# Attention to feed-forward on one core: where sums, clips, bias rows and the first tile's normalisation stand

## What was changed

Six things change at the seam.

- In tiles 14 and 15 VectorE takes the softmax sums ahead of both clips; in tiles 4 to 13 the first clip stays ahead of the sum.
- The normalisation of tile 0 (`x_norm(0)`), its integers (`x_integers(0)`) and its inverse rows on GpSimd go from tile 15 to tile 14, behind that tile's sums, clip and multiply.
- The bias work goes a tile later: `bias_part(0)` from tile 13 to 14, `bias_rest(0)` from tile 14 to the end of 15, `bias_part(1)` from inside tile 15 to behind the loop.
- On ScalarE the second rounding of tile 14 (`tern(14, 1)`) goes to tile 15, behind the high parts and ahead of the exponential; that of tile 15 goes behind the last high parts, and the table load for Silu behind it.
- The values of the feed-forward use `B23` for the first half and `B45` for the second instead of the reverse, so that the first bias rows wait for the last low parts (`a_pTl`), and the second half for the last addition (`a_x1`).
- The wait of TensorE for the last turned weight units goes from ahead of the feed-forward to behind the first bias rows.

```diff
--- before.py
+++ after.py
@@ -460,9 +460,9 @@
                     pool.wait_ge(u_gam, NM)
                     pool.memset(xqr[:, :, D:D + P], 0.0).then_inc(f_r0, 1)
                     pool.wait_ge(f_r0, 1)
-                if t == NT - 1:
+                attend(t, t % 2)
+                if t == NT - 2:
                     inverse_rows(0, 0, 0)
-                attend(t, t % 2)
 
             def add_outcome(t):
 
@@ -658,6 +658,8 @@
                     sums(t, s)
                 if t:
                     prob_high(t - 1, 1 - s)
+                if t == NT - 1:
+                    tern(t - 1, 1)
                 act.wait_ge(a_sub, t + 1)
                 act.activation(prob[:, s, :], prob[:, s, :], ACT.Exp, scale=scl[:, 2:3]).then_inc(a_exp, 1)
                 if t == 0:
@@ -666,23 +668,25 @@
                     normal(t + 2, s)
                     if t:
                         x_part(t + 2)
-                if t == NT - 1:
-                    x_integers(0, 0, 0)
-                    bias_part(1)
                 if t == 0:
                     sums(0, 0)
+                if t == NT - 2:
+                    bias_part(0)
                 if t >= TB:
                     tern(t, 0)
-                    tern(t, 1)
-                if t == NT - 3:
-                    bias_part(0)
+                    if t < NT - 2:
+                        tern(t, 1)
+                if t == NT - 2:
+                    x_integers(0, 0, 0)
 
             v_high_part(NJ - 2, 0)
             v_high_part(NJ - 2, 1)
             for t in range(NT):
                 attend(t, t % 2)
+            bias_part(1)
+            prob_high(NT - 1, 1)
+            tern(NT - 1, 1)
             act.activation(spare_act[:, :], ones[:, 0:1], ACT.Silu)
-            prob_high(NT - 1, 1)
             x_integers(1, 1, 0)
 
             def outcome_of(t, s):
@@ -952,7 +956,7 @@
                 attend(t, t % 2)
 
             def val_bank(c):
-                return (B45[c % 2], B23[:, c % 2, :])[c // 2]
+                return (B23[:, c % 2, :], B45[c % 2])[c // 2]
 
             def bias_rows(t, s, h, i):
 
@@ -961,13 +965,13 @@
                     pe.wait_ge(l_xT[s], 16 * (i + 1))
                 if first:
                     pe.wait_ge(s_brow, 1)
-                    pe.wait_ge(a_x1, NT)
+                    pe.wait_ge(a_pTl, 2 * NT)
                 else:
                     pe.wait_ge(f_silu, NC * t + 2 * h)
                     if old(t, 1):
                         pe.wait_ge(f_h, NC * t - NC + 2 * h + 2)
                     else:
-                        pe.wait_ge(a_pTl, 2 * NT)
+                        pe.wait_ge(a_x1, NT)
                 for g in range(4):
                     bank = B01[:, g, :] if g < 2 else val_bank(2 * h + g - 2)
                     rows = slice(32 * g, 32 * g + 32)
@@ -986,6 +990,9 @@
             def gate_val(t, s, h, i):
 
                 bias_rows(t, s, h, i)
+                if not old(t, 1) and h == 0:
+                    for k in range(2):
+                        pe.wait_ge(l_t[k], 16 * (NT - TB))
                 if old(t, 1) or h:
                     for c in range(2 * h, 2 * h + 2):
                         product(s, c, B01[:, c % 2, :], wgT).then_inc(f_g, 1)
@@ -1020,8 +1027,6 @@
             for c in range(2):
                 product(0, c, B01[:, c, :], wgT, first=True)
             mix(NT - 1, 1, B - 1)
-            for i in range(2):
-                pe.wait_ge(l_t[i], 16 * (NT - TB))
             for t in range(4):
                 forward(t, t % 2, t // 2)
             pairs(pe, 4, NT - 4, forward)
@@ -1247,10 +1252,7 @@
                                   smax[:, s, :].unsqueeze(2).to_broadcast((P, H, L)), ALU.subtract).then_inc(a_sub, 1)
                 if t:
                     prob_low(t - 1, 1 - s)
-                if t == NT - 1:
-                    for part in range(5):
-                        x_norm(0, 0, part)
-                if t >= TB:
+                if TB <= t < NT - 2:
                     clip(t, 0)
                 dve.wait_ge(a_exp, t + 1)
                 dve.tensor_reduce(ssum[:, s, :], p, X, ALU.add).then_inc(a_sum, 1)
@@ -1262,9 +1264,14 @@
                     v_low_part(NJ - 1, 0)
                 if 0 < t < NT - 2:
                     x_part_low(t + 2)
+                if t >= NT - 2:
+                    clip(t, 0)
+                if t == NT - 2:
+                    for part in range(5):
+                        x_norm(0, 0, part)
                 if t >= TB:
                     clip(t, 1)
-                if t == NT - 2:
+                if t == NT - 1:
                     bias_rest(0)
             def bias_rest(n):
 
@@ -1312,7 +1319,7 @@
                     dve.wait_ge(f_hq, 2 * t - 2)
                 dve.wait_ge(f_silu, NC * t + c + 1)
                 dve.wait_ge(f_v, NC * t + c + 1)
-                bank = (B45[c % 2], B23[:, c % 2, :])[c // 2]
+                bank = (B23[:, c % 2, :], B45[c % 2])[c // 2]
                 dve.scalar_tensor_tensor(out=hid[:, s, 512 * c:512 * c + 512], in0=bank, scalar=unscale[:, s, 1:2],
                                          in1=gate[:, 2 * s + c // 2, 512 * (c % 2):512 * (c % 2) + 512],
                                          op0=ALU.mult, op1=ALU.mult).then_inc(f_h, 1)
```

## What the kernel has to compute

```python
# x: (4, 512, 512), ctx: (4, 64, 128), f32
x = x + tanh(g_xattn) * xattn(layernorm(x), ctx, ...)      # 16 heads, 64 context rows, softmax over them
x = x + tanh(g_ffn) * ffn(layernorm(x), ...)

def bit_linear(x, w, b):                                   # hidden 2048, model 512
    scale_x = 127.0 / clip(max(abs(x), axis=-1), 1e-5)
    x_dq = clip(round(x * scale_x), -128, 127) / scale_x   # 8-bit integers per row
    gamma_w = clip(mean(abs(w)), 1e-5)
    w_dq = clip(round(w / gamma_w), -1, 1) * gamma_w       # ternary weights
    return x_dq @ w_dq.T + b

def ffn(x): return bit_linear(silu(bit_linear(x, gate_w, gate_b)) * bit_linear(x, val_w, val_b), out_w, out_b)
```

## Where the time went without the edit

| what | us |
| --- | --- |
| time, median of 3 runs (lowest, highest) | 483.12 (483.02, 483.29) |
| time of the profiled execution | 483.14 |
| its span | 481.4 |
| TensorE busy (matmuls) | 463.8 (96%) |
| VectorE busy | 394.8 (82%) |
| ScalarE busy | 299.5 (62%) |
| TensorE, holes at the seam: before the turning of tile 14, the turning of tile 15, the mix of tile 15, the first bias rows | 0.99, 0.89, 1.64, 0.94 |
| VectorE, normalisation of tile 0 (L1198 to L1210) in tile 15 | 280.63 to 282.85 |
| the seam, from the scores of tile 14 to the first bias rows | 262 to 298.5 |

### Profiler output for the unedited kernel

One profiled execution on the slowest core, in us unless ns is written; L12 is line 12 of the kernel. 1 busy time (PEld: TensorE's weight loads), 2 busy tenths in 40 slices (PEclk: granted clock), 3 DMA queues, 4 the chain that ended last, 5 costly groups with the idle time before them and its releaser, 6 DMA issues.

```text
span 481.4 us, 7129 instructions
## 1 busy us (share of the span) xinstructions
PE 463.8 (96%) x2358; PEld 229.3 (48%) x2358; DVE 394.8 (82%) x730; ACT 299.5 (62%) x429; POOL 123.4 (26%) x183
## 2 busy tenths in 40 slices
PE   7997999999899999999999997999999999999996
PEld 6776784433444444544544443444444444444442
DVE  2388687656968999999999997999998989888783
ACT  3665997655755888888867863544555544555440
POOL 0000000002322222233332231234544444443510
PEclk9999999999999999999999999999999999999999
DMA  8997000057657999999979952142443344433424
GB/s 258 336 391 304 1 0 1 0 177 273 187 195 188 245 261 236 296 233 241 226 161 216 213 117 63 36 81 57 94 102 79 80 94 91 93 82 80 101 67 109
DMA packets 120381, 73.00 MB, mean 152 GB/s; under 512 B 96160, under 2 KB 102816, under 8 KB 119840
## 3 DMA queue, kind: packets, MB, share of 16 engines
q1 hardware_dynamic: 119520, 72.31, 59.0%
q10 hardware_dynamic: 832, 0.33, 0.3%
HBM read 45.61 MB, written 4.19 MB: 103 GB/s over the span
## 4 chain that ended last, share of the span: by engine, by line
PE 59%; DVE 23%; ACT 11%; issue 4%; DMA 2%; POOL 1%; ACTq 0%; DVEq 0%; POOLq 0%
PE B L982 23%; PE B L1004 10%; DVE RA L1171 7%; PE B L866 5%; PE B L835 4%; ACT RA L603 4%; PE B L893 3%; PE B L921 3%; DVE ssum L1256 3%; DVE RA L1163 3%; ACT RA L610 2%; PE B L974 2%; PE B L777 1%; PE B L758 1%; PE B L820 1%
## 5 line engine op out<-in xcount | busy, mean ns | idle before, releaser
L982 PE MATMUL B<-GA,RA 128*128 128x512 bf16 x512 | 116.2, 380 | 0.0
L893 PE MATMUL B<-GA,RA 128*128 128x512 f16 x384 | 86.2, 379 | 1.1 <-DVE RA L1246 1.1
L921 PE MATMUL B<-VA,RA 128*128 128x512 f16 x384 | 85.3, 379 | 1.6 <-DVE RA L1163 1.6
L982 PEld LDWEIGHTS B<-GA,RA 128*128 128x128 bf16 x512 | 47.5, 98 | 59.9 <-issue 7.3
L707 ACT ACTIVATE GA<-B,unscale 128x512 f32<-128x512 f32 x64 | 43.2, 686 | 35.9 <-PE B L982 31.1
L1004 PE MATMUL B<-VA 128*128 128x512 bf16 x256 | 59.8, 379 | 1.1 <-DMA VA<-VA 1.1
L893 PEld LDWEIGHTS B<-GA,RA 128*128 128x128 f16 x384 | 37.1, 98 | 48.2 <-issue 5.0
L921 PEld LDWEIGHTS B<-VA,RA 128*128 128x128 f16 x384 | 37.5, 98 | 45.0 <-issue 2.1
L1316 DVE SCALAR_TENSOR_TENSOR VA<-B,unscale,GA 128x512 f32<-128x512 f32 x64 | 47.0, 746 | 13.3 <-PE B L982 10.8
L435 POOL TENSOR_TENSOR RA<-RA,rsum 128x1024 f32<-128x1024 f32 x16 | 36.2, 2262 | 78.6 <-DVE rsum L1260 78.6
L1004 PEld LDWEIGHTS B<-VA 128*128 128x128 bf16 x256 | 25.0, 98 | 31.6 <-DVE XA L1364 1.6
(11 more groups left out here) (138 smaller groups left out, 689.9 us busy)
## 6 DMA issues: line engine op xcount, KB each, us to landing
RA<-L_ffn_gate_w SPq DMA_DIRECT2D x16, 512.0 KB, 4.5
RA<-L_ffn_out_w SPq DMA_DIRECT2D x16, 512.0 KB, 5.2
RA<-L_ffn_val_w SPq DMA_DIRECT2D x16, 512.0 KB, 5.6
VA<-L_xattn_Wq SPq DMA_DIRECT2D x4, 1024.0 KB, 12.6
XA<-L_xattn_Wo SPq DMA_DIRECT2D x4, 1024.0 KB, 13.7
XA<-x SPq DMA_DIRECT2D x4, 1024.0 KB, 10.1
out<-XA SPq DMA_DIRECT2D x16, 256.0 KB, 2.2
VA<-L_xattn_w_kc_q SPq DMA_DIRECT2D x4, 384.0 KB, 5.2
```

What stands on the lines that cost most here:

```text
L893: mm = pe.matmul(B01[:, half, :], xnT[:, s, xp, m, :], GA[:, gp, m, b, 512 * half:512 * half + 512], start=(n == 0), stop=(n == 3 * DM - 1))
L921: mm = pe.matmul(B45[s][:, :], probT[:, s, pp, j, :], VA[:, b, vp, j, :], start=(j == 0 and n == 0), stop=(j == NJ - 1 and n == 2))
L982: mm = pe.matmul(bank, xqT[:, s, m, :], w[:, c // 2, 2 * (c % 2):2 * (c % 2) + 2, :, m, :], start=(first and m == 0), stop=(not first and ...
```

## A guess before measuring

TensorE works almost gapless from about 300 us, so only the seam's holes (4.5 us) can be won. With the last mix as gate, 0.4 us there plus 0.94 us behind gives about 1.3 us: 481.8 us, range 480.3 to 483.4.

## On the chip

The edit hardly moved the run time (-0.25%).

The changed kernel took 481.85 us (median; 481.45 to 482.51) against 483.22 us (482.55 to 483.46) for the kernel before: a ratio of 0.9975, 95% interval 0.9966 to 0.9984. That is 1.4 us, 0.3% less. The profiled execution took 482.51 us, the longest of its runs, with a span of 480.7 us against 481.4 us.

The account below looks back on a forecast made before the run.

Parts of the forecast that it names:

- a last mix of the attention 0.4 us earlier: At the seam's gate: the last mix was expected near 291.8 us instead of 292.18 us, a gain of 0.4 us.
- a hole of 0.94 us gone behind it: Before the first bias rows: value rows write banks needing only probability parts, so this fourth hole goes, counted as 0.94 us.
- The holes before the two turnings: TensorE's waits for GpSimd before transposing probabilities in tiles 14 and 15, 0.99 and 0.89 us: both were to go.
- a new one came before the mix of tile 14: Tile 14's low parts slip about 1 us while TensorE arrives 1 us earlier, opening a new hole of about 1.1 us.
- the sums' order: Tile 14's 0.81 us clip leaves the softmax sum's path; sums first in tile 15 should remove the second hole, 0.89 us.
- the cause that the prediction named: In tile 14, VectorE has tile 0's normalisation, 2.2 us by the table, beside GpSimd's multiply; the low parts slip.
- The way to a slower kernel: Tile 15's second weight unit loads late, sliding its steps 2 us; last mix 294 us, time near 484.1; slower chance 0.11.

## Review

### Why the time was as predicted, and where the sum was wrong

The forecast was 481.8 us, and 481.85 us was measured. The sum had two terms, a last mix of the attention 0.4 us earlier and a hole of 0.94 us gone behind it. Both were wrong in size, and the errors cancelled: that the total came out within 0.05 us is luck.

**The main cause is Silu's table load.** Silu is the function of the feed-forward's gates, and its first use brings the instruction ACT_TABLE_LOAD with it; a small activation ahead of the gates makes that first use. In the kernel before, ScalarE loaded the table so (1.28 us and the small activation of 0.20 us) between its last roundings and the high parts of tile 15, while TensorE waited for the low parts made from them (a hole of 1.65 us). Moving only the load behind those high parts made the kernel before take 481.92 us where it took 483.38 us beside it, as much as the whole change gave; in the trace this one move brought 1.29 of the 1.42 us that the whole change brings by the first bias rows of tile 2. Moving only the load back in the changed kernel put it at 483.0 us or more. In that trace the last mix came 0.82 us later, and 0.36 us of its gain remained, so up to 0.6 us may belong to the rest of the change when the load stands in the chain. The Trainium skill, page "ScalarE: Activation LUTs", section "What ACT_TABLE_LOAD costs", gives about 1283 ns for the load, and the trace agrees with 1.28 us. The about 1380 ns that it adds for draining the engine were not seen here: the roundings ended at 288.71 us and the high parts began at 290.13 us, 1.42 us for load and small activation together.

**The last mix was expected 0.4 us earlier; it came 1.18 us earlier. This is the step that failed.** The prediction argued from the bias work and never priced the table load, though the diff moves it. The changed kernel's trace has the mix at 291.88 us where 291.8 was forecast, which looks exact. But the scores of tile 15 start 0.88 us later in that trace than in the one of before, for reasons ahead of the change. Counted from those scores the mix moved from 23.13 to 21.95 us. What it did price is visible too: VectorE's bias remainder (1.28 us from 289.25 us) stands ahead of the last low parts, which start 1.33 us behind the high parts, where it was 0.62 us in the kernel before. That took back some of what the load gave.

**The 0.94 us hole before the first bias rows was counted in full; it was worth 0.25 us.** The hole did go, as the value rows no longer wait for the addition of tile 15. But that wait hid another. From this addition to tile 2 VectorE has no idle time worth the name (statistics of tile 3, products of gate and value, integers of tile 0's hidden row), ScalarE's gates wait for it, and TensorE meets them at the bias rows of tile 2 of the feed-forward. There the hole grew from 0.18 to 0.94 us. With the banks swapped back, the first hole was 0.94 and the second 0.18 us again, and tile 2 came 0.25 us later. With 1 us of tile 3's statistics moved ahead of the addition, out of VectorE's chain, the second hole shrank to 0.18 us, tile 2 came 0.74 us earlier, and the time was 481.31 us. So 0.4 + 0.94 = 1.3 us was forecast, and 1.18 + 0.24 = 1.42 us happened.

**The holes before the two turnings went, as forecast, and a new one came before the mix of tile 14, as forecast: 0.81 us where 1.1 us was expected.** The two holes gain nothing for the time by themselves: with only the table load moved in the kernel before, both stayed (1.00 and 0.89 us) and the time was as short. What TensorE wins there it waits for later, since the last mix is set by VectorE and ScalarE. Nor did the sums' order close them as the prediction had it: with the clips back ahead of the sums, 0.26 us returned before the turning of tile 14 and nothing before that of tile 15, so the rest is due to the other moves at the seam; which of them was not tried. The new hole has the cause that the prediction named, a VectorE step beside GpSimd's multiply. The first step of tile 0's normalisation started 0.55 us behind the start of that multiply and took 2.12 us instead of 0.54 us. With this one step ahead of the sum it took 0.54 us, the reduction behind it ran beside the multiply and was not stretched (0.68 us), the last mix came 1.38 us earlier, and the kernel took 480.47 us. With the clips ahead of the sums again it took 480.60 us. Sums first, taken alone, thus cost the changed kernel 1.3 us (1.19 us at tile 2 by the trace), by where it put that step. The Trainium skill, page "SBUF — State Buffer", section "Who interferes with whom", has the rule: the two engines share a pair of ports as an exclusive lock, held by whoever starts first; instructions like this step can take it, reductions never do. The trace agrees in both orders: 0.54 us when the step started 0.17 us ahead of the multiply, 2.12 us when behind it.

**The way to a slower kernel did not happen.** There a late load of tile 15's second weight unit was to slide everything by 2 us. Its clip ran without a wait for the load in the changed kernel; it took 2.39 us instead of 0.81 us beside GpSimd's multiply, and the last mix came 1.18 us earlier, not 2 us later.

What was only argued: of the changes other than the table load only the bank order and the place of the clips were tried by themselves, so the share of the bias work is read from the trace alone. How much of the forward chain on VectorE a further change could move was not tried beyond the statistics. Eight of the nine traces start the scores of tile 15 between 268.98 and 270.23 us; the ninth, at 271.67 us, had a dip of the clock at 48 us. Why the holes ahead of the seam, which wait for a DMA and for GpSimd, differ from trace to trace was not looked into.

### What to carry to other kernels

Before a hole of TensorE is counted as a gain, look for the next point at which it meets the same slower engine: a wait that is removed is worth only what the chain behind it moves. Price every instruction that a change moves on an engine which another waits for, a table load too; here that single line brought 1.29 of 1.42 us. And where GpSimd works beside a full VectorE, put reductions into its time and keep scaling and clipping steps between SBUF tiles out of it: one such step in the wrong place cost 1.3 us. A kernel with the change and that step moved was faster than the change itself (480.47 against 481.85 us). Compare traces from a common event close to the change, not from the start of the span.

### What the runs showed of the hardware that was not expected

With the table load back in the chain of the changed kernel, a hole of 2.43 us before the last mix was followed by a dip of the granted TensorE clock in the profiled execution: 0.50 from 292 to 294 us and 0.67 from 294 to 296 us, so half of the full 2.4 GHz for a while, and 1.69 us more for the same 24 matmuls. Six more of the eleven executions had the same mean clock of 0.996 and were as slow; that their dip stood in the same place is likely, and not shown. The hole of 1.65 us in the same place of the kernel before was followed by none: the granted clock of its trace stayed at 1.00 from 286 to 298 us. A wait of 0.8 us more on the path could thus cost 2.5 us.

The same was seen in one other place. In the profiled execution of the kernel with one step of the normalisation moved, TensorE waited 2.45 us for a load from 44 us on, and the granted clock was 0.65 from 46 to 50 us (third last number of the second line) and 0.50 in the last 2 us of these; the kernel before had 1.42 us in that place and no dip:

```profile
46.64 1.41 PE L824 MATMUL B<-ident,XA 128*128 128x128 f32 x8 [2.45 <-DMA XA<-L_xattn_Wo]
```

```profile
46.00:50.00 4.00, 3.36 (x14) 2.95 (x15) 1.63 (x3) 2.76 (x6) 0.00 (x0) 0.65 0.02 9
```

The other five executions of that kernel were at full clock, so such a dip comes and goes from one execution to the next. The Trainium skill, page "TensorE: Matmul & The Clock Gate", section "What's actually happening", tells of a gate that passes either all or half of the clock's pulses by how busy the engine has been; the two levels agree with the trace.

Where VectorE and GpSimd meet, GpSimd is stretched as well, by less. The same multiply of 128x1024 took 2.40 us when a clip had started 0.17 us ahead of it, 2.13 us when the shorter step of the normalisation had, and 1.90 us when none had (tile 15, with the clips ahead of the sums). The profiler's spans on GpSimd are rough, so this is read from three cases and not from a test.
